# The low parts of the first expert weights, moved from VectorE to POOL

## The edit

VectorE no longer has the `split` step; POOL has it, with the same operands, the same wait and the same semaphore. The lists of places of all four engines are new. Cut to the heads of the lists, the whole list of POOL, and the function:

```diff
 PE_PLACES = [
     ("warm", 0, -1, 0), ("warm", 1, -1, 0), ("agg0", 0, -1, 0), ("warm", 2, -1, 0), ("hid0", 0, -1, 0),
-    ("hid0_end", 0, -1, 0), ("warm", 3, -1, 0), ("x1", 0, -1, 0), ("agg0", 1, -1, 0), ("hid0", 1, -1, 0),
-    ("hid0_end", 1, -1, 0), ("warm", 4, -1, 0), ("x1", 1, -1, 0), ("xt0", 0, -1, 0), ("warm", 5, -1, 0),
+    ("hid0_end", 0, -1, 0), ("warm", 3, -1, 0), ("x1", 0, -1, 0), ("warm", 4, -1, 0), ("agg0", 1, -1, 0),
+    ("hid0", 1, -1, 0), ("hid0_end", 1, -1, 0), ("warm", 5, -1, 0), ("x1", 1, -1, 0), ("xt0", 0, -1, 0),
     ("warm", 6, -1, 0), ("score0", 0, -1, 0), ("warm", 7, 0, 2), ("rows0", 0, 1, 2), ("b2mix0", 0, 1, 3),
...
 ACT_PLACES = [
     ("agg0", 0, -1, 0), ("hid0", 0, -1, 0), ("hid0_end", 0, -1, 0), ("split", 0, -1, 0), ("agg0", 1, -1, 0),
-    ("hid0", 1, -1, 0), ("hid0_end", 1, -1, 0), ("split", 1, -1, 0), ("xt0", 0, -1, 0), ("rows0", 0, 1, 3),
-    ("split", 2, 1, 3), ("xt0", 1, 2, 1), ("split", 3, 2, 1), ("agg0", 2, 2, 2), ("hid0", 2, 2, 3),
-    ("hid0_end", 2, 3, 2), ("split", 4, 6, 3), ("xt0", 2, 8, 3), ("split", 5, 11, 0), ("rows0", 1, 11, 0),
+    ("hid0", 1, -1, 0), ("hid0_end", 1, -1, 0), ("xt0", 0, -1, 0), ("split", 1, -1, 0), ("split", 2, 0, 1),
+    ("rows0", 0, 0, 3), ("xt0", 1, 2, 1), ("agg0", 2, 2, 1), ("split", 3, 2, 1), ("hid0", 2, 2, 3),
+    ("hid0_end", 2, 3, 2), ("split", 4, 8, 1), ("xt0", 2, 9, 3), ("split", 5, 11, 2), ("rows0", 1, 12, 1),
...
 DVE_PLACES = [
-    ("stats0", 0, -1, 0), ("eye", 0, -1, 0), ("norm0", 0, -1, 0), ("stats0", 1, -1, 0), ("norm0", 1, -1, 0),
-    ("eye", 1, -1, 0), ("x1", 0, -1, 0), ("stats1", 0, -1, 0), ("norm1", 0, -1, 0), ("split", 0, -1, 0),
-    ("split", 1, -1, 0), ("gate", 0, -1, 0), ("x1", 1, -1, 0), ("xt0", 0, -1, 0), ("stats1", 1, -1, 0),
-    ("score0", 0, -1, 0), ("stats0", 2, -1, 0), ("norm1", 1, -1, 0), ("eye", 2, -1, 0), ("norm0", 2, -1, 0),
-    ("split", 2, 0, 1), ("block", 0, 1, 2), ("split", 3, 2, 1), ("xt0", 1, 2, 3), ("score0", 1, 4, 3),
+    ("stats0", 0, -1, 0), ("norm0", 0, -1, 0), ("eye", 0, -1, 0), ("stats0", 1, -1, 0), ("gate", 0, -1, 0),
+    ("eye", 1, -1, 0), ("norm0", 1, -1, 0), ("x1", 0, -1, 0), ("stats1", 0, -1, 0), ("norm1", 0, -1, 0),
+    ("x1", 1, -1, 0), ("xt0", 0, -1, 0), ("stats1", 1, -1, 0), ("score0", 0, -1, 0), ("stats0", 2, -1, 0),
+    ("norm1", 1, -1, 0), ("eye", 2, 0, 0), ("norm0", 2, 0, 3), ("xt0", 1, 2, 1), ("block", 0, 3, 2),
...
 POOL_PLACES = [
-    ("stats0", 0, -1, 0), ("norm0", 0, -1, 0), ("stats0", 1, -1, 0), ("norm0", 1, -1, 0), ("stats1", 0, -1, 0),
-    ("stats1", 1, -1, 0), ("stats0", 2, -1, 0), ("degree", 0, -1, 0), ("norm0", 2, -1, 0), ("stats1", 2, -1, 0),
-    ("stats3", 0, -1, 0), ("fuse_w", 0, -1, 0), ("stats2", 0, -1, 0), ("res1", 0, -1, 0), ("score1", 0, -1, 0),
-    ("stats3", 1, -1, 0), ("res1", 1, -1, 0), ("stats2", 1, -1, 0), ("score1", 1, -1, 0), ("stats4", 0, -1, 0),
-    ("res2", 0, -1, 0), ("score2", 0, -1, 0),
+    ("stats0", 0, -1, 0), ("norm0", 0, -1, 0), ("stats0", 1, -1, 0), ("split", 0, -1, 0), ("stats1", 0, -1, 0),
+    ("norm0", 1, -1, 0), ("split", 1, -1, 0), ("stats1", 1, -1, 0), ("stats0", 2, -1, 0), ("norm0", 2, -1, 0),
+    ("split", 2, -1, 0), ("split", 3, -1, 0), ("stats1", 2, -1, 0), ("degree", 0, -1, 0), ("stats3", 0, -1, 0),
+    ("fuse_w", 0, -1, 0), ("res1", 0, -1, 0), ("split", 4, -1, 0), ("split", 5, -1, 0), ("score1", 0, -1, 0),
+    ("stats3", 1, -1, 0), ("stats2", 0, -1, 0), ("stats2", 1, -1, 0), ("res1", 1, -1, 0), ("score1", 1, -1, 0),
+    ("stats4", 0, -1, 0), ("res2", 0, -1, 0), ("score2", 0, -1, 0),
 ]
...
@@ gpsimd
+            def split(i):
+                pool.wait_ge(s["w_hi_done"], SPLITS.index(i) + 1)
+                at = slice(i * PIECE, (i + 1) * PIECE)
+                nc.gpsimd.tensor_tensor(w_lo[:, at], stage[:, i, :], w_hi[:, at].bitcast(F32), ALU.subtract)\
+                    .then_inc(s["w_lo_done"], 1)
@@ vector
-            def split(i):
-                dve.wait_ge(s["w_hi_done"], SPLITS.index(i) + 1)
-                at = slice(i * PIECE, (i + 1) * PIECE)
-                V.tensor_tensor(w_lo[:, at], stage[:, i, :], w_hi[:, at].bitcast(F32), ALU.subtract)\
-                    .then_inc(s["w_lo_done"], 1)
```

More of the change, by code:

```diff
@@ L69 @@
     ("warm", 0, -1, 0), ("warm", 1, -1, 0), ("agg0", 0, -1, 0), ("warm", 2, -1, 0), ("hid0", 0, -1, 0),
[2 rows of a table removed]
[2 rows of a table added]
     ("warm", 6, -1, 0), ("score0", 0, -1, 0), ("warm", 7, 0, 2), ("rows0", 0, 1, 2), ("b2mix0", 0, 1, 3),
[5 rows of a table removed]
-    ("supp_t", 0, 33, 1), ("supp", 0, 34, 1), ("conv", 0, 35, 0), ("fuse", 0, 36, 0), ("xt2", 0, 38, 3),
[5 rows of a table added]
+    ("b2mix1", 1, 33, 3), ("supp", 0, 34, 2), ("conv", 0, 35, 0), ("fuse", 0, 36, 0), ("xt2", 0, 38, 3),
     ("score2", 0, 39, 3), ("rows2", 0, 42, 0), ("b2mix2", 0, 42, 0),
@@ L82 @@
     ("agg0", 0, -1, 0), ("hid0", 0, -1, 0), ("hid0_end", 0, -1, 0), ("split", 0, -1, 0), ("agg0", 1, -1, 0),
[6 rows of a table removed]
[6 rows of a table added]
 ]
 DVE_PLACES = [
[4 rows of a table removed]
-    ("split", 2, 0, 1), ("block", 0, 1, 2), ("split", 3, 2, 1), ("xt0", 1, 2, 3), ("score0", 1, 4, 3),
-    ("b2add0", 0, 4, 3), ("x1", 2, 5, 2), ("stats1", 2, 5, 3), ("block_scale", 0, 6, 3), ("norm1", 2, 8, 1),
-    ("xt0", 2, 9, 0), ("split", 4, 10, 0), ("score0", 2, 11, 2), ("fuse_w", 0, 14, 1), ("b2add0", 1, 16, 2),
-    ("block_turn", 0, 16, 3), ("split", 5, 17, 0), ("stats3", 0, 18, 3), ("fuse_end", 0, 19, 0), ("stats2", 0, 20, 0),
[5 rows of a table removed]
[12 rows of a table added]
 ]
@@ L486, in fuse_exp @@
                 nc.gpsimd.tensor_tensor(fw[2][:, :], pow_base[:, 0:5], fw[1][:, :], ALU.pow).then_inc(s["fuse_pow"], 1)
-            steps = {"stats0": lambda n: rstd_pow(0, n), "stats1": lambda n: rstd_pow(1, n),
+            def split(i):
[3 more added lines that the diff above has]
+                    .then_inc(s["w_lo_done"], 1)
+            steps = {"split": split, "stats0": lambda n: rstd_pow(0, n), "stats1": lambda n: rstd_pow(1, n),
                      "stats2": lambda n: rstd_pow(2, n), "stats3": lambda n: rstd_pow(3, n),
@@ L717, in _ @@
                      "x3c": x3c_add, "block": block_prepare, "block_scale": block_scale, "block_turn": block_turn,
-                     "hid1": hid1_half, "conv": conv_relu, "split": split, "fuse_w": fuse_start, "fuse_end": fuse_finish}
+                     "hid1": hid1_half, "conv": conv_relu, "fuse_w": fuse_start, "fuse_end": fuse_finish}
             V.memset(warm[:, :], 0.0).then_inc(s["warm_set"], 1)
```

## The computation

```python
x = x + gnn0(norm(x), adj)     # relu(((1+eps)x + adj@x) @ W1 + b1) @ W2 + b2
x = x + moe0(norm(x))          # top 2 of 8 experts chosen by a gate, hidden width 256, gelu
x = x + gnn1(norm(x), adj)     # 25 tokens, 5 node groups, two graph convolutions, fused
x = x + moe1(norm(x))          # t + sum over experts of share * y, top 2 of 8, width 128
# an expert, of both layers:
h = gelu(t @ w1[e] + b1[e]);  y = h @ w2[e] + b2[e]
```

## The kernel as it stood

| | |
|---|---|
| median of 3 runs | 135.81 us (135.72 to 139.01) |
| the profiled execution's own time | 136.45 us |
| its span on the slowest core (core 1) | 134.7 us; the others 132.7 to 134.3 |
| PE busy | 124.0 us (92%), 891 matmuls |
| DVE busy | 92.2 us (68%), 384 instructions |
| ACT busy | 52.9 us (39%) |
| POOL busy | 21.1 us (16%), 29 instructions |
| chain that ended last | PE 81%, DVE 6%, DMA 5%, issue 2%, ACT 1%, SPq 1%, POOL 1% |

### One profiled run, no edit

One profiled execution on the slowest core, in us unless ns is written; L12 is line 12 of the kernel. 1 busy time (PEld: TensorE's weight loads), 2 busy tenths in 40 slices (PEclk: granted clock), 3 DMA queues, 4 the chain that ended last, 5 costly groups with the idle time before them and its releaser, 6 DMA issues.

```text
span 134.7 us, 2583 instructions; the slowest of 8 cores (132.7 to 134.7 us)
## 1 busy us (share of the span) xinstructions
PE 124.0 (92%) x891; PEld 109.4 (81%) x891; DVE 92.2 (68%) x384; ACT 52.9 (39%) x106; POOL 21.1 (16%) x29
## 2 busy tenths in 40 slices
PE   6995998999999999999999999999999999988820
PEld 4673796869999998898969999698997999886810
DVE  0626589968967753766566386799998379988830
ACT  4042436563646654645425423216040433332400
POOL 2235023060300000015111030025110002220000
PEclk9999599999999999999999999999999999999996
DMA  4899999300000000000000000000000000000010
GB/s 109 172 298 297 305 353 312 110 0 0 5 0 2 8 5 0 0 6 4 5 0 0 0 0 0 7 13 0 2 0 5 0 12 26 25 5 2 22 47 24
DMA packets 4186, 7.34 MB, mean 55 GB/s; under 512 B 436, under 2 KB 2016, under 8 KB 4046
## 3 DMA queue, kind: packets, MB, share of 16 engines
q1 hardware_dynamic: 4030, 7.09, 17.4%
q10 hardware_dynamic: 144, 0.10, 0.4%
HBM read 6.56 MB, written 0.52 MB: 53 GB/s over the span
## 4 chain that ended last, share of the span: by engine, by line
PE 81%; DVE 6%; DMA 5%; issue 2%; ACT 1%; SPq 1%; POOL 1%; DVEq 0%
PE y L772 34%; PE z L750 8%; PE z L752 8%; PE z L751 8%; DMA x_in<-in_x 5%; PE pb L795 2%; PE y L919 2%; PE pa L844 2%; PE pc L885 2%; DVE out_c L515 1%; PE pb L802 1%; PE pb L844 1%; PE pc L802 1%; PE pc L876 1%; PE pb L876 1%
## 5 line engine op out<-in xcount | busy, mean ns | idle before, releaser
L772 PE MATMUL y<-stage,hid 128*128 128x128 f32 (+2 forms) x416 | 59.1, 277 | 0.5 <-DVE out_c L515 0.5
L772 PEld LDWEIGHTS y<-stage,hid 128*128 128x128 f32 (+2 forms) x416 | 52.6, 182 | 6.6 <-issue 4.1
L371 ACT ACTIVATE hid<-z,tiny 128x256 f32<-128x256 f32 (+3 forms) x72 | 38.3, 543 | 36.2 <-PE z L752 36.1
L515 DVE SCALAR_TENSOR_TENSOR x<-y,chosen,x 128x128 f32<-128x128 f32 x64 | 19.3, 345 | 15.4 <-PE y L772 14.8
L750 PE MATMUL z<-xt_hi,w_hi 128*128 128x256 f32 (+3 forms) x72 | 29.1, 404 | 0.0
L752 PE MATMUL z<-xt_hi,w_lo 128*128 128x256 f32 (+3 forms) x72 | 23.0, 320 | 0.0
L751 PE MATMUL z<-xt_lo,w_hi 128*128 128x256 f32 (+3 forms) x72 | 23.0, 320 | 0.0
L515 DVE SCALAR_TENSOR_TENSOR out_r<-y,share,out_r 103x128 f32<-103x128 f32 x64 | 18.0, 343 | 3.4 <-PE y L772 2.5
L453 POOL TENSOR_TENSOR rstd<-var_eps,pow_half 128x2 f32<-128x2 f32 (+4 forms) x11 | 9.0, 815 | 71.4 <-DVE var_eps L556 71.4
L752 PEld LDWEIGHTS z<-xt_hi,w_lo 128*128 128x128 f32 x72 | 13.6, 188 | 0.7
L750 PEld LDWEIGHTS z<-xt_hi,w_hi 128*128 128x128 f32 x72 | 13.8, 191 | 0.5 <-issue 0.3
(11 more groups left out here) (166 smaller groups left out, 133.4 us busy)
## 6 DMA issues: line engine op xcount, KB each, us to landing
stage<-in_e_w SPq DMA_DIRECT2D x12, 256.0 KB, 9.1
late_in<-in_late SPq DMA_DIRECT2D x1, 1408.0 KB, 12.9
out_rest<-out_r SPq DMA_DIRECT2D x2, 206.0 KB
gnn<-in_gnn SPq DMA_DIRECT2D x1, 320.0 KB, 5.5
x_in<-in_x SPq DMA_DIRECT2D x2, 128.0 KB, 4.5
adj<-in_adj SPq DMA_DIRECT2D x2, 128.0 KB, 4.4
x_in<-in_x SPq DMA_DIRECT2D x1, 256.0 KB, 8.8
adj<-in_adj SPq DMA_DIRECT2D x1, 256.0 KB, 9.0
```

The costliest lines, as they stand in the source:

```text
L371: nc.scalar.activation(hid[:, q % HID_RING, 0:w], z[q % Z_RING][:, 0:w], ACT.Gelu, bias=bias)\
L515: last = V.scalar_tensor_tensor(out=dst[0:r, b, :], in0=y[i % Y_RING][0:r, j * P:(j + 1) * P], scalar=weights_of[kind][0:r, b, e:e + 1], i ...
L772: last = mm(y[i % Y_RING][0:r, j * P:(j + 1) * P], hid[:, q % HID_RING, j * r:(j + 1) * r], stage[:, piece, at:at + P], start=(c == 0), st ...
```

## On the chip

Slower: a run takes 1.3% more time than it did.

The changed kernel takes 137.63 us (median of 4 runs, 136.83 to 138.09) where the kernel before took 135.78 us in the same comparison: a ratio of 1.0132, with a 95% interval of 1.0072 to 1.0191. It is slower, by 1.3%; the prediction had 134.7 us and a range up to 136.1.

What follows compares the result with a forecast made beforehand. The prediction took TensorE to bound the kernel where the moved work stands, with gains only in the first 30 us. Its terms, 0.4 + 0.4 + 0.5 - 0.2 = 1.1 us, gave 134.7 us, between 133.4 and 136.1.

Steps and rivals of the forecast that it cites:

- POOL has that time free: Six subtractions moved to POOL: about 1.26 us each there, some 7.6 us in all, claimed to fit in its free time.
- First term: Group 1 before the loop: eye addition runs during VectorE's 0.82 us wait for POOL, so agg0 starts 0.4 us sooner.
- Second term: First gate rows: ScalarE copies them earlier, which can remove TensorE's 0.60 us wait for them; counted as 0.4 us.
- Third term: Slow core, 12.5 to 18.5 us: four warm matmuls fill idle time before the clock's fall; at most 1.7 us, counted 0.5.
- The way to slower that was named: POOL, in strict order, delivers low parts of pieces 1 to 3 late; one split on the chain costs 1.26 us: 137.1 us.
- The 0.2 us against it: Ahead of x1: two more warm matmuls were expected to cost about 0.2 us, subtracted from the gains.
- VectorE's 4.1 us as such come back almost nowhere: Six subtractions leaving VectorE free 4.1 us there, claimed to shorten the kernel almost nowhere because TensorE bounds it.
- that TensorE bounds the loop: Main stretch: TensorE busy 49.96 of 50 us at the full clock, VectorE 35.34, so TensorE was taken as the bound.

## Review

### Why the prediction was wrong

**The step that failed: "POOL has that time free".** The prediction gave POOL's longer subtractions no price unless they came late, because POOL was busy for 21.1 of 134.7 us. Its time was free, but VectorE's is not independent of it. While POOL runs a 128x512 subtraction of the weights (a split), some VectorE instructions on SBUF are held until it ends: the two norm instructions of group 1, which scale x_in, took 1.54 instead of 0.60 us, the addition of epsilon to the variances, over two columns, 0.73 instead of 0.17 us. Six subtractions of 0.69 us left VectorE and its busy time on the slowest core stayed at 92.2 us. The Trainium skill states the rule in "SBUF — State Buffer", section "Who interferes with whom": VectorE in a two-port mode, or with two SBUF inputs against a GpSimd instruction that reads SBUF, shares a port pair with GpSimd, and whichever comes first blocks the other for the whole instruction. The traces of POOL's 128x512 instructions agree, and show also what goes free. In the timeline below, of core 6 of the changed kernel, the accumulations (y in PSUM, x in SBUF) run 0.60 us for two beside POOL. The reduction of 128x512 elements (one input, in SBUF) takes 0.69 us as before. The last sum over four columns, both inputs in SBUF, takes 1.19 instead of 0.16 us. So it is not enough that an instruction works from SBUF to SBUF. Held in these traces were the TENSOR_SCALAR instructions on SBUF (norm, epsilon addition) and those with two tensors in SBUF; BATCH_NORM_STATS2, BATCH_NORM_AGGREGATE, MAX8 and TENSOR_REDUCE kept their lengths within 0.02 us beside such splits.

```profile
22.96 1.27 POOL L460 TENSOR_TENSOR x_in<-x_in,gnn 128x512 f32<-128x512 f32 x1 [1.23 <-DVE normed L568]
23.13 0.60 DVE L521 SCALAR_TENSOR_TENSOR x<-y,chosen,x 128x128 f32<-128x128 f32 x2
23.65 1.12 DVE L654 TENSOR_TENSOR block<-block,tiny 128x512 f32<-128x512 f32 x1
...
24.18 2.96 POOL L491 TENSOR_TENSOR w_lo<-stage,w_hi 128x512 fp32r<-128x512 f32 x2
...
24.81 0.69 DVE L658 TENSOR_REDUCE degree<-block 128x4 f32<-128x512 f32 x1
...
25.97 1.19 DVE L660 TENSOR_TENSOR safe_degree<-degree,no_degree 128x4 f32<-128x4 f32 x1
```

**Main cause of the outcome.** The loss has two parts, by the times about one per cent each. With the two early POOL subtractions moved away from the first norm of group 1 and the epsilon addition (onto a second norm for which TensorE waits at most 0.05 us), and the order of the work from loop step 24 on put back, the kernel took 1.001 times the kernel before (0.997 to 1.005); with the first edit alone 1.0107, with the second alone 1.0098, with neither 1.0132 and, measured again, 1.0170. The first part is POOL's hold on VectorE: 0.31 us in loop steps 0 and 1 on every core, and about 1.2 us ahead of the loop on the cores where the subtraction of piece 0 happened to start before the norm pair had ended, two to five of eight. Two POOL subtractions whose result nothing reads, added to the kernel before at these two places, made it 1.0169 times as long; 1.1 of those 2.3 us are seen in the stages of its trace, the rest is likely falls of the clock. The second part is the new order itself: 0.66 us in steps 24 to 40, gone with the old order there; in the traces VectorE took more other work ahead of an accumulation that frees one of TensorE's banks, and TensorE waited 0.41 us. Which item of the new order does it was not tried.

**First term, 0.4 us, the graph layer's first matmuls (agg0) of group 1 sooner.** VectorE did add the unit matrix to adj (the eye addition) while POOL worked on the rstd, the reciprocal root of the variances. Nothing came of it on the slowest core: the addition held POOL in turn (rstd 0.96 us beside it, 0.71 us where POOL had begun first), and then the split held the norm. TensorE waited 1.10 us where it had waited 1.13. On one undisturbed core the interval from statistics to agg0 did fall, from 2.94 to 2.46 us. But the term does not come back with the hold gone: with the early subtractions moved away it was 3.13 us in the median of the cores (2.73 to 4.09). There TensorE came to agg0 on all eight cores without idle time, straight from the four warm matmuls that the change puts ahead of it.

**Second term, 0.4 us, gate rows sooner, by an earlier copy on ScalarE.** TensorE's wait for the rows fell from 0.60 to 0.35 us, but a new one of 0.39 us came ahead of it, since the chosen experts came late behind the held epsilon addition. Without that hold the first two steps took 3.44 us instead of 3.69: the term was right in kind and 0.25 us in size, and the changed kernel did not have it.

**Third term, 0.5 us, the clock, which added warm matmuls should hold up.** In the profiled run the slowest core had the full clock from 12.5 to 18.5 us, where before it had 0.72. But the median to be improved held next to nothing of that fall: of 25 later executions of the kernel before, 21 had no core at a mean clock of 0.980 or less and took 134.85 to 136.24 us, while the profiled one, with 0.979, took 136.45. Nor did the falls go away: when the changed kernel was measured again, the slowest core of the profiled run fell, earlier. In the stretches of its core 5 (4 to 9 and 9 to 12.5 us) the granted clock, the third number from the end, is 0.82 and 0.76, so part of the time at 1.2 GHz. TensorE was busy 3.14 of 5 us in the stretch in which the fall began; what set it off is not shown, as core 4 of the first trace was busy 3.36 of 5 us there and kept 1.00:

```profile
4.00:9.00 5.00, 3.14 (x20) 2.45 (x20) 3.11 (x16) 0.47 (x2) 1.51 (x3) 0.82 0.88 233
9.00:12.50 3.50, 3.48 (x19) 2.62 (x19) 0.92 (x3) 1.47 (x3) 1.43 (x2) 0.76 1.03 316
```

**The way to slower that was named** was late low parts, at 137.1 us. The measured 137.63 us came near that number, but by luck: the way was another, and no trace shows TensorE waiting for POOL's low parts.

**The 0.2 us against it**, two more warm matmuls ahead of x1, no run shows alone.

**What the prediction left out.** It looked at no place beyond the first 30 us except the subtractions of the last two pieces, though the diff rewrote all lists; the 0.66 us of the steps from 24 on lie there. The judgement that VectorE's 4.1 us as such come back almost nowhere held in its outcome: with both losses undone the kernel is no faster than before. Its reason, that TensorE bounds the loop, was hardly put to the test, because VectorE was still busy for 91.8 us in that kernel.

### What to carry to other kernels

Before work moves from VectorE to POOL, list the VectorE instructions that will run beside it: here TENSOR_SCALAR on SBUF and whatever reads two tensors in SBUF stopped until the 128x512 POOL instruction ended, while accumulations with one input in PSUM, statistics, reductions and MAX8 went on. Price the POOL instruction on every chain that passes through such a VectorE instruction, not on POOL's idle time, and remember that an item queued right behind the POOL instruction that releases VectorE can start first, as it did here by 0.05 us. When an order of work is changed as a whole, compare the stages of the loop one by one: the loss may lie where nothing was moved.

### What was unexpected of the hardware

- POOL won the race by 0.05 us: the split behind the rstd began at 11.05 us, the norm that waited for that rstd at 11.10, and its first instruction ended only 1.28 us later.
- The hold works in both directions: POOL's rstd over two columns took 0.96 us beside VectorE's eye addition and 0.71 us where POOL came first. POOL's subtraction of piece 2 took 1.73 us instead of 1.27 beside VectorE's product of two SBUF tiles.
- Being first by the profile's times was not enough for a small POOL instruction: on core 6 the rstd began 0.02 us ahead of the eye addition, and that took its 0.48 us all the same.
- A small instruction pays as much as a large one: 128x4 elements took 1.19 us instead of 0.16.
- The hold is by kind of instruction and not by where it works alone: beside one and the same split of core 5 two aggregations from SBUF to SBUF took their 0.25 us, and the epsilon addition behind them 0.73 instead of 0.17.
